# A gate as four silus in one place on ScalarE, and a reordered front

## The diff under test

ScalarE makes the whole gate at step 19: it loads the table set that holds silu, runs one silu for each of the four tiles with the normalisation as its scale and bias, and loads the table set of exponential and logarithm again. The exponential and logarithm stages, the buffer `sigma` and the two products on GpSimd go. `take_y` waits for its own tile's gate. In the front, ScalarE does the silu of tile 1 and the tap of tile 3 ahead of the first absolute value of the linear layer's weight, and the exponential of `a_log` ahead of the copy of `b_turned`.

```diff
-POOL_GATE_AT = (9, 12)
...
-SIGMOID_AT = {19: (0, 0), 21: (0, 1), 25: (0, 2), 27: (0, 3), 34: (1, 0), 36: (1, 1), 38: (1, 2), 40: (1, 3)}
+GATE_AT = 19
...
@@ gpsimd
-            def make_gate(half):
-
-                pool.wait_ge(s_sigma, 3 * (half + 1))
-                tiles = slice(half * ET // 2, (half + 1) * ET // 2)
-                pool.tensor_tensor(gate[:, tiles, BEFORE:], gate[:, tiles, BEFORE:], sigma[:, tiles, :],
-                                   ALU.mult).then_inc(s_gate, 1)
...
-                if group in POOL_GATE_AT:
-                    make_gate(POOL_GATE_AT.index(group))
...
@@ scalar
-            def sigmoid(half, stage):
...
+            def make_gate():
+
+                act.wait_ge(s_newton[0], NEWTON + 3)
+                act.preload_act_table_set("silu_and_others")
+                for e in range(ET):
+                    act.activation(gate[:, e, BEFORE:], gate[:, e, BEFORE:], ACT.Silu, bias=neg_shift[:, e:e + 1],
+                                   scale=rstd[0][:, e:e + 1]).then_inc(s_gate, 1)
+                act.preload_act_table_set("natural_log_exp_and_others")
...
             tap(2)
-            absolute(0)
             silu_u(1)
             tap(3)
+            absolute(0)
             absolute(1)
...
             act.activation(x_dbl[0:2 * DS + DR, :], proj[0:2 * DS + DR, :], ACT.Copy).then_inc(s_x_dbl, 1)
+            act.activation(a_pos[:], a_log, ACT.Exp).then_inc(s_a_exp, 1)
             act.wait_ge(s_b_turned, 1)
...
                 logarithm(0, piece)
-                if piece == 0:
-                    act.activation(a_pos[:], a_log, ACT.Exp).then_inc(s_a_exp, 1)
...
-                if k in SIGMOID_AT:
-                    sigmoid(*SIGMOID_AT[k])
+                if k == GATE_AT:
+                    make_gate()
...
@@ vector
             def take_y(et):
                 dve.wait_ge(s_summed, NP * (et + 1))
-                dve.wait_ge(s_gate, et // 2 + 1)
+                dve.wait_ge(s_gate, et + 1)
```

More of the change, by code:

```diff
@@ L176, in build @@
         gate_stats = sb("gate_stats", [P, ET, 6])
-        sigma = sb("sigma", [P, ET, OWN])
         x1T = sb("x1T", [P, ET, OWN])
@@ L261, in build @@
         s_summed = sem("s_summed")
-        s_centred = sem("s_centred")
-        s_sigma = sem("s_sigma")
         s_gate = sem("s_gate")
```

## The computation

```python
def reference(x, ctx, in_proj_w, conv_w, conv_b, x_proj_w, dt_proj_w, dt_proj_b, A_log, D, w_ff, b_ff):
    z = layernorm(x)                                  # over the last axis
    h = einsum('ed,bld->bel', in_proj_w, ctx)         # (4, 512 channels, 512 steps)
    u = silu(causal_conv4(h, conv_w) + conv_b[None, :, None])
    x_dbl = einsum('ke,bel->bkl', x_proj_w, u)        # 16 + 16 + 16 rows: dt_lo, Bm, Cm
    delta = softplus(einsum('er,brl->bel', dt_proj_w, dt_lo) + dt_proj_b[None, :, None])
    A = -exp(A_log)                                   # (512, 16)
    for l in range(512):                              # 16 states for every channel
        state = state * exp(delta[:, :, l, None] * A) + (delta * u)[:, :, l, None] * Bm[:, None, :, l]
        y[:, :, l] = einsum('ben,bn->be', state, Cm[:, :, l])
    y = (y + D[None, :, None] * u) * silu(z)          # silu(z) is the gate
    x = x + y                                         # laid out as x is
    q = ternary(w_ff)                                 # -1, 0, 1 at 0.7 of each row's mean |w|
    return x + layernorm(x) @ q.T + b_ff
```

## Baseline

| what | value |
|---|---|
| time before, median of 3 | 121.33 us (120.84 to 121.46) |
| the profiled execution: its time | 121.2 us |
| its span, slowest core (core 2) | 119.4 us |
| spans of the eight cores | 118.1 to 119.4 us |
| granted TensorE clock of the cores | 0.980 to 1.000 |
| busy: TensorE, VectorE, ScalarE, GpSimd | 103.6, 101.8, 84.9, 91.1 us |

### Its profile

How to read it: one execution, slowest core, us unless ns; L and a number is a source line. 1 busy time by engine, 2 the same in 40 slices (tenths; PEclk the granted TensorE clock), 3 DMA queues, 4 the chain that set the end, 5 groups by cost and what they waited for, 6 DMA issues and landing times. The chain is left out here.

```text
span 119.4 us, 1625 instructions; the slowest of 8 cores (118.1 to 119.4 us)
## 1 busy us (share of the span) xinstructions
PE 103.6 (87%) x456; PEld 76.5 (64%) x456; DVE 101.8 (85%) x268; ACT 84.9 (71%) x199; POOL 91.1 (76%) x60
## 2 busy tenths in 40 slices
PE   6999959968987799998694799976999999999980
PEld 6974126845767598586482685854678788679620
DVE  2068789999989999999991969999999998999481
ACT  4036777799999989999299955993999897201110
POOL 0009797799988999999999999497999995763300
PEclk9999999999999999999999679999999999999999
DMA  3986181189985740000000000000000000000004
GB/s 66 253 231 235 16 287 50 29 207 152 178 312 238 243 128 33 0 0 0 0 0 0 3 0 0 0 3 0 3 5 0 0 0 0 3 0 0 0 0 176
DMA packets 3531, 8.51 MB, mean 71 GB/s; under 512 B 273, under 2 KB 817, under 8 KB 3522
## 3 DMA queue, kind: packets, MB, share of 16 engines
q1 hardware_dynamic: 3522, 8.41, 25.2%
HBM read 7.85 MB, written 0.56 MB: 70 GB/s over the span
## 5 line engine op out<-in xcount | busy, mean ns | idle before, releaser
L343 POOL TENSOR_TENSOR drive<-du,b_rows 128x1024 f32<-128x1024 f32 x16 | 37.6, 2357 | 1.5 <-DVE du L834 1.1
L665 PE MATMUL early_drive<-diag_b,duT 128*128 128x256 f32 x128 | 34.0, 392 | 4.4 <-DVE early_decay L852 3.9
L497 ACT ACTIVATE decay<-own_delta,a_pos 128x256 f32<-128x256 f32 x64 | 29.5, 464 | 5.1 <-DVE weighted L873 3.0
L688 PE MATMUL y_sum<-weighted,front 128*128 128x256 f32 x128 | 32.8, 389 | 0.0
L357 POOL TENSOR_TENSOR weighted<-weighted,c_rows 128x1024 f32<-128x1024 f32 (+1 forms) x13 | 28.5, 2193 | 4.9 <-DVE weighted L873 4.8
L481 ACT ACTIVATE early_decay<-reach,a_pos 128x256 f32<-128x256 f32 x64 | 31.5, 497 | 0.0
L665 PEld LDWEIGHTS early_drive<-diag_b,duT 128*128 128x128 f32 x128 | 23.8, 195 | 10.8 <-DVE early_decay L852 5.9
L873 DVE TENSOR_TENSOR_SCAN weighted<-decay,drive 128x512 f32<-128x512 f32 x24 | 29.3, 1221 | 0.0
L688 PEld LDWEIGHTS y_sum<-weighted,front 128*128 128x128 f32 x128 | 24.6, 195 | 5.6 <-issue 2.5
L852 DVE SCALAR_TENSOR_TENSOR early_decay<-early_decay,early_drive 128x256 f32<-128x256 f32 x64 | 25.8, 417 | 1.7 <-PE early_drive L665 1.1
L802 DVE SCALAR_TENSOR_TENSOR conv<-decay,front,conv 128x511 f32<-128x511 f32 (+5 forms) x9 | 5.8, 658 | 5.4 <-ACT conv L433 5.2
(11 more groups left out here) (110 smaller groups left out, 147.1 us busy)
## 6 DMA issues: line engine op xcount, KB each, us to landing
c_rows<-bc_scratch SPq DMA_DIRECT2D x4, 512.0 KB, 15.6
b_rows<-bc_scratch SPq DMA_DIRECT2D x3, 512.0 KB, 11.8
w_ff<-in_w_ffn SPq DMA_DIRECT2D x1, 1024.0 KB, 7.9
gate<-in_rows SPq DMA_DIRECT2D x1, 1024.0 KB, 6.7
x1T<-in_xT SPq DMA_DIRECT2D x1, 512.0 KB, 19.2
out<-x1b SPq DMA_DIRECT2D x2, 256.0 KB, 2.0
front<-in_front SPq DMA_DIRECT2D x1, 450.5 KB, 7.0
front<-in_front SPq DMA_DIRECT2D x1, 397.0 KB, 4.0
```

What stands on the lines that cost most here:

```text
L343: pool.tensor_tensor(drive[:, group % DRIVE_RING], du[:, et % 2, BEFORE:].unsqueeze(1).broadcast_to([P, GN, OWN]), b_rows[:, g * GN:(g + 1 ...
L497: last = act.activation(decay[:, pair % DECAY_RING, half:half + OWN], own_delta[:, et % 2, :], ACT.Exp, scale=a_pos[:, et, n:n + 1])
L665: last = pe.matmul(early_drive[:, pair % 2, c * PN * P:(c + 1) * PN * P], duT[:, et % 2, c, :], diag_b[:, g, c, j:j + PN, :].rearrange("p ...
L688: last = pe.matmul(y_sum[:, 0:OWN], ident, weighted[:, group % WEIGHTED_RING, pair % PG * PN + i, :], start=False, stop=(p == NP - 1 and i ...
```

## A guess before measuring

The prediction took VectorE to set the pace through the main loop. Its terms, -2.7 + 2.7 - 0.5 - 0.4, summed to about -0.9 us, so 120.4 us, with a range of 119.2 to 121.8 us.

## Measured

Change in run time: -0.36%.

The changed kernel takes 120.80 us (median of 20 runs) beside 121.34 us for the kernel before (20 runs). The ratio is 0.9964, with a 95% interval of 0.9950 to 0.9979, which is a gain of 0.44 us (0.25 to 0.61). Disturbed runs are left out of the ratio.

What follows compares the result with a forecast made beforehand.

Steps and rivals of the forecast that it cites:

- the removed wait: At the first take of y: VectorE's 2.67 us gap, waiting for GpSimd's late gate product, goes with that product: -2.7 us.
- the front: In the front: VectorE's 0.58 us wait for the tap of tile 3 shrinks, the chain through the thresholds follows: -0.5 us.
- the block and what it does to VectorE: ScalarE's two table loads and four silus, some 4.7 us, make VectorE stand 1.9 us, plus 0.8 by step 23: +2.7 us.
- the low clock: After the gap at 63 to 66 us: the granted clock's dip to 0.83 may shrink, -0.4 us on average.
- GpSimd's second product and ScalarE's later gate work: GpSimd's second product and ScalarE's 3 us of gate work at steps 34 to 40 lie behind full VectorE: nothing directly.

## Review

### Why the prediction was right in its direction and wrong in its size

The forecast was 0.9 us faster, 120.4 us, as the sum of four terms: -2.7 us for a wait of VectorE that goes, +2.7 us for new waits, -0.5 us in the front, -0.4 us for the clock. The measured gain is 0.44 us (0.25 to 0.61). Two terms were taken too large, that of the removed wait (-2.7 us where seven of eight cores had 2.09 to 2.18) and that of the front (-0.5 us where the front alone brought 0.2).

**The main cause.** Two waits of VectorE of nearly the same length were exchanged. Before, it stood 2.1 to 2.2 us (seven of eight cores) at the first take of y for GpSimd's gate product. Now it stands 1.88 and 0.59 us for the early decay, behind a block of 4.68 us on ScalarE of which 2.56 us are table loads. Each half was tried by itself. With the loads left out and an affine operation in place of silu, the kernel took 117.65 us, 2.7% under the kernel before. With nothing changed but the product one group earlier in GpSimd's order, it took 118.95 us, 1.6% under. With the whole gate changed and the front as before, it took 120.87 against 120.90 us (ratio 1.0002, interval 0.9974 to 1.0030): the exchange is worth nothing that can be measured.

**Right: the block and what it does to VectorE.** Forecast were a block of about 4.7 us on ScalarE at step 19, a wait of VectorE of 1.9 us at step 20 and 0.8 us more by step 23. Measured were 4.68, 1.88 and 0.59 us, so these waits came to 2.47 us where the term was 2.7.

**Failed by its size: the wait that was removed.** The term was -2.7 us, read on the slowest core of one execution. That core had 2.67 us; the other seven had 2.09 to 2.18, and with the front alone changed all eight had 2.14 to 2.17. On the slowest core GpSimd had also waited 0.49 us for a load of the B rows, and its stretch from the first early sum to the first take of y was that much longer (38.40 against 37.89 us), so the two belong together, though no run takes that wait away. The exchange was therefore not neutral but +0.35 us on seven cores: 37.89 became 38.25 us.

**Failed by its size: the front.** The term was -0.5 us, from a wait of 0.58 us for the tap of tile 3 on the same core; with the front's new order alone the kernel gained 0.2 us (ratio 0.9983, interval 0.9969 to 0.9998). The old order put ScalarE's silu and tap behind the landing of the weight, and the threshold stood 7.00 to 7.75 us behind the first tap product of tile 1; with the new order it stands at 7.00 to 7.01 on all eight cores of the changed kernel. That is 0.41 us on average, but the runs show three reasons why the time gains less.

- How long the old order held the threshold back differs from one execution to the next. Its mean over eight cores was 7.42 us in the profiled execution of the kernel before, 7.20 with the gate alone changed, and 7.04 with only the gate product moved, all three with the old front.
- An earlier threshold can meet another wait. On 4 of the 24 profiled cores with the new order, and on none of the 24 with the old one, VectorE then stood 0.79 us for the signs of the weight from GpSimd, and on these four the first early sum came 10.08 us behind the threshold in place of 9.61.
- The core that got its own data last (first tap product at 11.22 us) had 7.00 us already, because the weight was there by then. The latest threshold of any core was at 18.37 us; with 7.01 us behind each core's tap product it would have been at 18.23.

Over all cores of the runs that the ratio counts, the mean span with the front alone changed is 118.19 us, where it was 118.29: 0.1 us, and not 0.4.

**Right in kind: the low clock.** The forecast was that the granted clock would fall less once one long stall was cut in two, for -0.4 us. In the profiled execution of the kernel before, four of eight cores had the low clock behind the wait for the product and took 35.44 to 35.56 us from the first to the third take of y, the others 34.52. In that of the changed kernel all eight took 34.53 to 34.54. What this is worth in the time of the slowest core wasn't isolated. The exchange costs 0.35 us and the gate alone measured 0.0, which leaves about 0.3 us to it, but the interval of that run (0.9974 to 1.0030) is as wide as the effect. The spans of all cores point the same way. From the kernel before (23 runs) to the one with the gate alone changed (11 runs), the mean span of the cores with a granted clock of 0.99 or more went from 118.00 to 118.36 us, which is the cost of the exchange; that of the cores below 0.99 went from 118.66 to 118.58 us. But the changed gate also had dips that the kernel before didn't have: a mean clock of 0.970 or less stands in 6 of its 88 core records, and in none of the 184 of before, and in five of its 11 runs such a core was the slowest, at 119.0 to 120.0 us. So the new pauses bring dips of their own, and what the changed gate saves by the clock on one core it can lose on another.

**Right: GpSimd's second product and ScalarE's later gate work bring nothing here.** Between the first and the third take of y the cores with a full clock take 34.52 us before and 34.53 after.

Set against each other, +0.35 us for the exchange, -0.2 for the front and about -0.3 for the clock make about -0.15 us. The measured -0.44 has an interval that ends at -0.25, and those of the parts are of the same size, so the parts don't contradict it, but they don't close it to a tenth; the rest stays open. The exchange by itself was no gain: the direction came out as forecast by the two smaller terms.

### What to carry to other kernels

Before a wait is removed by giving its work to another engine, move the work within its own engine's order: here the product's input was ready 3.9 to 4.5 us before the product began, and one group earlier brought 1.6%, where another way of computing it brought 0.4%. A switch of table sets in the middle of a loop costs both loads at one spot, so compare loads plus work with the lead that the engine has there over its consumer, and count the next lump of work behind it too.

A term read from the slowest core of one execution is partly what made it the slowest. Read the same wait on all cores, and ask what a saving gives to the core that comes last.

### What the runs showed of the hardware

In these traces the low clock of TensorE cost time only where VectorE, or ScalarE ahead of it, waited for TensorE just then. In the profiled execution of the changed kernel, core 6 had it as well, but earlier: the clock was at 1.00 from 59 to 60 us and at 0.53 from 60 to 61. The windows of that core:

```profile
core 6: us, PE busy (x) PEld busy (x) DVE busy (x) ACT busy (x) POOL busy (x), PEclk, DMA share, GB/s
...
58.00:62.00 4.00, 2.58 (x8) 2.06 (x8) 3.97 (x10) 1.94 (x6) 2.11 (x2) 0.76 0.00 0
62.00:66.00 4.00, 4.00 (x20) 3.16 (x19) 4.00 (x13) 4.00 (x12) 3.92 (x3) 0.82 0.00 0
66.00:70.00 4.00, 4.00 (x21) 3.51 (x20) 4.00 (x13) 4.00 (x11) 4.00 (x2) 1.00 0.01 2
```

VectorE is busy for 7.97 of 8 us while the clock is at 0.76 and 0.82, and the core loses nothing: its span is 118.2 us. In the kernel before, a dip some six microseconds later (0.50 from 66 to 68 us on core 0) came with a wait of VectorE of 0.81 to 0.93 us for TensorE and cost 0.92 to 1.04 us (35.44 to 35.56 us from the first to the third take of y, against 34.52). With only the gate product moved, cores 1 to 4 had the low clock from about 78 to 82 us, and it cost nothing: from the first to the third take of y all eight cores took 35.17 to 35.19 us. The Trainium skill, "TensorE: Matmul & The Clock Gate", section "What's actually happening", says that the clock is at half rate unless activity releases it. The traces agree as to the level (0.50 in a window of 2 us behind a half idle stretch).

Which cores get the low clock differs between cores of one execution with the same pauses: in the kernel before all eight waited more than 2 us at the same place, and four had the low clock afterwards.

The other place where it cost was the front. With the gate changed and the old front, cores 0, 4, 5 and 6 took 10.36 to 10.39 us from the threshold to the first early sum, the other four 9.61 to 9.62. On core 0 ScalarE waited 0.84 us for a product of TensorE there, and VectorE 0.70 us for ScalarE's early decay behind it. The four cores with the longer stretch show the low clock between about 21 and 27 us, as in the clock row of the page (40 equal slices, in tenths) of the slowest of them, core 5:

```profile
PEclk9999999859999999999967999999999999999999
```

Its second dip, between about 60 and 66 us, cost nothing that the stretches show: from the first to the third take of y it took 34.52 us. Whether the old front calls for the dip at 21 to 27 us isn't shown: in the two other profiled executions with that front, no core has it.
